# A graph network in one program: keys spread by TensorE, spans of two pieces, 128-row transfers, one-hots on ScalarE

## The edit

In the adjacency stage each row of keys is spread over the partitions by two TensorE products into PSUM, of the scaled destinations and of the sources, in the type F32R, instead of by broadcast transfers through DRAM. The filler edges behind the 53125 get distinct source columns. The spans have two pieces instead of four, over six slots instead of five; the extra rows of `h` are gathered at group 12 instead of 26 of 52; the tables of the attention's steps are made by matrix products instead of 464 small ScalarE copies. In both expert layers the indirect transfers carry 128 rows instead of 125, with spare rows in DRAM for the three that are added. In the weighted sums, ScalarE makes the one-hots as relu(1 - |column - destination|) in three activations, VectorE adds the sums straight out of PSUM, and GpSimd copies the weights.

```diff
@@ -207,27 +206,25 @@
...
-    SLOTS_A = 5
-    LEADS = [0, 4, 8, 12, 16, 20, 24, 27, 28, len(PIECES)]
+    SLOTS_A = 6
+    LEADS = list(range(0, len(PIECES) - 2, 2)) + [len(PIECES) - 2, len(PIECES)]
...
-    EARLY_ROWS = 24
-    KROWS = 4
-    AT_LAST, AT_WIDE, AT_RES, AT_BASE = 40, 52, 64, 76
+    EARLY_ROWS = 18
+    HX_GROUP = 12
+    AT_LAST, AT_WIDE, AT_RES, AT_BASE, AT_STEP = 34, 40, 46, 52, 58
...
-        key = sb("key", [RB, 2 * BE])
-        e_src = sb("esrc", [128, ET], I32)
...
-            sb(nm, [128, ET]) for nm in ("edst", "ew", "srcc", "dstc", "keyc", "row", "extra"))
+        key = sb("key", [RB, 2, 2 * BE], F32R)
+        ident_r = sb("identr", [RB, RB], F32R)
...
+        row = sb("row", [128, ET])
+        total = row
...
-        w_rest = sb("wrest", [128, ET])
-        total = row
@@ -260,21 +242,33 @@
...
-        step_blk = sb("stepblk", [1, TAB], I32)
-        base = sb("base", [128, TAB])
...
+        early = s.side_t.rearrange("p c n -> p (c n)")
+        used = [0]
+        def of_side(partitions, cols):
+            used[0] += cols
+            return early[0:partitions, used[0] - cols:used[0]]
+        w_rows, src_f, dst_f, place_no = (of_side(RB, 2 * BE) for _ in range(4))
+        e_w, w_rest, srcc, dstc, keyc, extra = (of_side(128, ET) for _ in range(6))
+        blk_no, blk_at, hit_le, hit_at = (of_side(HALF, NB) for _ in range(4))
+        base = of_side(128, TAB)
+        chosen = of_side(RB, 2 * TAB).rearrange("p (u q) -> p u q", u=2)
...
-        keys_in = [sem(f"ki{k}") for k in range(SLOTS)]
@@ -331,14 +320,17 @@
...
+            pool.wait_ge(made, 11)
+            pool.memset(s.h_mem[FIRST_SPARE:128, :], 0.0).then_inc(spare_ok, 1)
+            pool.wait_ge(spare_ok, 1)
...
-            pool.tensor_copy(w_three[:, :, 0], e_w[:, :]).then_inc(w_split, 1)
+            pool.tensor_copy(w_three[:, :, 0], e_w).then_inc(w_split, 1)
...
-            pool.tensor_tensor(w_rest[:, :], e_w[:, :], w_three[:, :, 0], ALU.subtract).then_inc(w_split, 1)
+            pool.tensor_tensor(w_rest, e_w, w_three[:, :, 0], ALU.subtract).then_inc(w_split, 1)
...
-            pool.tensor_copy(w_three[:, :, 1], w_rest[:, :]).then_inc(w_split, 1)
+            pool.tensor_copy(w_three[:, :, 1], w_rest).then_inc(w_split, 1)
...
-            pool.tensor_tensor(w_three[:, :, 2], w_rest[:, :], w_three[:, :, 1], ALU.subtract).then_inc(w_split, 1)
+            pool.tensor_tensor(w_three[:, :, 2], w_rest, w_three[:, :, 1], ALU.subtract).then_inc(w_split, 1)
@@ -355,10 +347,9 @@
...
-                if g == GROUPS // 2:
+                if g == HX_GROUP:
...
-                    pool.wait_ge(res_ok, 1)
@@ -380,12 +371,17 @@
...
-            v.tensor_copy(src_f, src_rows[:, :]).then_inc(rows_ok, 1)
+            dve.wait_ge(made, 12)
+            dve.wait_ge(rows_ok, 1)
+            link(v.scalar_tensor_tensor(out=src_f, in0=dst_f, scalar=float(N), in1=place_no, op0=ALU.is_ge,
+                                        op1=ALU.mult))
+            v.tensor_tensor(src_f, src_f, src_rows[:, :], ALU.add).then_inc(rows_ok, 1)
...
-            link(v.tensor_scalar(key[:, :], dst_f, float(N - 1), 4096.0, ALU.min, ALU.mult))
-            v.tensor_tensor(key[:, :], key[:, :], src_f, ALU.add).then_inc(key_ok, 1)
-            dve.wait_ge(made, 11)
+            v.tensor_copy(ident_r[:, :], s.ident[0:RB, 0:RB]).then_inc(key_ok, 1)
+            v.tensor_scalar(key[:, 0, :], dst_f, float(N - 1), 4096.0, ALU.min, ALU.mult).then_inc(key_ok, 1)
+            v.tensor_copy(key[:, 1, :], src_f).then_inc(key_ok, 1)
+            dve.wait_ge(made, 12)
@@ -430,11 +426,11 @@
...
             def compares(r):
-                dve.wait_ge(keys_in[r // KROWS % SLOTS], (r // KROWS // SLOTS + 1) * 16)
+                dve.wait_ge(spread, r + 1)
                 if r >= RING_S:
...
                 v.tensor_tensor(same[:, r % RING_S, :].rearrange("p (b e) -> p b e", b=EW),
-                                keys[:, r // KROWS % SLOTS, r % KROWS, :].rearrange("p (b e) -> p b e", b=EW),
+                                s.bank[r % 4][:, :].rearrange("p (b e) -> p b e", b=EW),
                                 keyc[:, r * EW:(r + 1) * EW].to_broadcast([128, EW, TE]), ALU.is_equal
@@ -478,19 +474,29 @@
...
                     dve.wait_ge(res_tr, 1)
-                    link(v.tensor_copy(blk_row[:, :], s.bank[6][0:1, 0:TAB]))
-                    link(v.tensor_tensor(node_row[:, :], q_row[:, :], blk_row[:, :], ALU.subtract))
-                    v.tensor_scalar_mul(base_row[:, :], node_row[:, :], -float(P)).then_inc(base_ok, 1)
-                    v.tensor_copy(step_blk[:, :], blk_row[:, :]).then_inc(tables_ok, 1)
-                    v.tensor_copy(s.step_node[:, :], node_row[:, :]).then_inc(tables_ok, 1)
-                    v.tensor_copy(s.step_at[:, :], s.bank[6][0:1, TAB:2 * TAB]).then_inc(tables_ok, 1)
+                    link(v.tensor_copy(blk_row, s.bank[6][0:1, 0:TAB]))
+                    link(v.tensor_tensor(node_row[:, :], q_row[:, :], blk_row, ALU.subtract))
+                    v.tensor_scalar_mul(base_row, node_row[:, :], -float(P)).then_inc(base_ok, 1)
+                    v.tensor_copy(s.step_node[:, :], node_row[:, :])
+                    v.tensor_copy(s.step_at[:, :], s.bank[6][0:1, TAB:2 * TAB]).then_inc(base_ok, 1)
                 if r == AT_BASE + 4:
                     dve.wait_ge(base_tr, 1)
-                    v.tensor_copy(base[:, :], s.bank[7][:, 0:TAB]).then_inc(tables_ok, 1)
+                    link(v.tensor_copy(base, s.bank[7][:, 0:TAB]))
+                    for u in range(2):
+                        ins = v.tensor_scalar(chosen[:, u, :], s.bank[7][0:RB, TAB:2 * TAB], block_no[:, u:u + 1], None,
+                                              ALU.is_equal)
+                    ins.then_inc(chosen_ok, 1)
+                if r == AT_STEP + 4:
+                    dve.wait_ge(steps_tr, 1)
+                    v.tensor_tensor(s.step_dst[:, :].rearrange("p (q g) -> p g q", g=G),
+                                    s.bank[6][:, 0:G * TAB].rearrange("p (g q) -> p g q", g=G),
+                                    base.unsqueeze(1).broadcast_to([128, G, TAB]), ALU.add)
+                    link(v.tensor_copy(s.step_src[:, :].rearrange("p (q g) -> p g q", g=G),
+                                       s.bank[7][:, 0:G * TAB].rearrange("p (g q) -> p g q", g=G)))
...
                 compares(r)
-                if r % 8 == 1 and r > 8:
+                if r % 8 == 0 and r > 0:
                     sums(r // 8 - 1)
@@ -573,17 +580,35 @@
...
                     pe.wait_ge(base_ok, 1)
-                    nc.tensor.matmul(s.bank[7][:, 0:TAB], s.ones[0:1, :], base_row[:, :], start=True, stop=True
-                                     ).then_inc(base_tr, 1)
+                    nc.tensor.matmul(s.bank[7][:, 0:2 * TAB], s.ones[0:1, :], step_rows[:, :, :].rearrange("p a q -> p (a q)"),
+                                     start=True, stop=True).then_inc(base_tr, 1)
+                if r == AT_STEP:
+                    pe.wait_ge(chosen_ok, 1)
+                    pe.wait_ge(base_ok, 2)
+                    for f, tab in enumerate((dst_f, src_f)):
+                        for g in range(G):
+                            for u in range(2):
+                                at = u * BE + g * TE
+                                last = nc.tensor.matmul(s.bank[6 + f][:, g * TAB:(g + 1) * TAB], tab[:, at:at + TE],
+                                                        chosen[:, u, :], start=(u == 0), stop=(u == 1))
+                    last.then_inc(steps_tr, 1)
             for r in range(RB):
-                pairs(r)
+                if r == 1:
+                    pe.wait_ge(w_split, 4)
+                if r >= 4:
+                    pe.wait_ge(compared, r - 3)
+                for f in range(2):
+                    last = nc.tensor.matmul(s.bank[r % 4][:, :], ident_r[:, r:r + 1].to_broadcast([RB, 128]),
+                                            key[:, f, :], start=(f == 0), stop=(f == 1))
+                last.then_inc(spread, 1)
+                if r > 0:
+                    pairs(r - 1)
                 blocks_to_steps(r)
+            pairs(RB - 1)
             pe.wait_ge(summed, BL // WCHUNK)
-            pe.wait_ge(tables_ok, 4)
             pe.wait_ge(h_ok, NT)
-            pe.wait_ge(cols_ok, 1)
             for i, (lo, hi) in enumerate(spans):
@@ -604,43 +629,31 @@
...
         def _(act):
-            act.wait_ge(key_ok, 1)
-            act.dma_start(s.key_dram, key[:, :]).then_inc(key_out, 16)
             act.wait_ge(cols_tr, 3)
-            nc.scalar.copy(e_w[:, :].rearrange("p (r i) -> p r i", i=EW),
+            nc.scalar.copy(e_w.rearrange("p (r i) -> p r i", i=EW),
                            s.bank[4][:, 0:ET].rearrange("p (i r) -> p r i", i=EW)).then_inc(w_in, 1)
-            act.wait_ge(key_out, 16)
-            for i in range(SLOTS):
-                spread_keys(act, i)
-            act.wait_ge(dstc_ok, 1)
```

(163 more changed lines are left out.)

9 lines of the change are left out of this document (2 added, 7 removed).

## The computation

```python
def _layernorm(x): return (x - mean(x)) / sqrt(var(x) + 1e-5)

def _L0_gnn_ref(ego, vals, W1, b1, W2, b2, rows, cols):      # rows = src, cols = dst
    side = segment_sum(vals[:, None] * ego[cols], rows, num_segments=N)
    return leaky_relu((ego + side) @ W1 + b1) + leaky_relu(ego * side @ W2 + b2)

def _L0_ffn_ref(xf, ...):            # 32 experts of 64 hidden units
    idx = argmax(xf @ router_w.T + router_b)
    return relu(relu(xf @ W1[idx] + b1[idx]) @ W2[idx] + b2[idx])

def _L1_gnn_ref(nfeat, attn_bias, Wq, Wk, Wv, Wo, src, dst):  # 8 heads of 32
    q, k, v = nfeat @ Wq.T * sqrt(32), nfeat @ Wk.T, nfeat @ Wv.T
    attn = einsum('ehd,ehd->eh', k[src], q[dst]) + attn_bias
    a = exp(attn - segment_max(attn, dst)[dst])
    a = a / segment_sum(a, dst)[dst]
    return segment_sum(v[src] * a[:, :, None], dst) @ Wo.T

def _L1_ffn_ref(x, Wg, bg, W1, b1, W2, b2):                   # 8 experts of 1024 hidden units
    top2 = top_k(x @ Wg.T + bg, 2); p = softmax(top2.scores)
    return sum(p[e] * (relu(x @ W1[e].T + b1[e]) @ W2[e].T + b2[e]) for e in top2)

x = x + _L0_gnn_ref(_layernorm(x), edge_weight, ..., src, dst)
x = x + _L0_ffn_ref(_layernorm(x), ...)
x = x + _L1_gnn_ref(_layernorm(x), edge_attr_8, ..., src, dst)
x = x + _L1_ffn_ref(_layernorm(x), ...)
```

## Baseline

| | |
|---|---|
| device time, median of 3 | 2889.52 us (2875.94 to 2927.28) |
| profiled execution: time, span | 2873.8 us, 2872.0 us |
| granted TensorE clock, mean | 0.831 |
| TensorE, VectorE, ScalarE, GpSimd busy | 1740.8, 1565.3, 776.0, 1401.5 us |
| adjacency stage: scatters start; last product | 45.0 to 596.9 us; 787.2 us |
| comparisons (L436) start | 26.2 to 250.4 us |
| 1950 to 2000 us (weighted sums): VectorE, TensorE, GpSimd, ScalarE busy | 50.00, 39.20, 41.19, 19.76 us |

### One profiled run, no edit

How to read it: one execution, slowest core, us unless ns; L and a number is a source line. 1 busy time by engine, 2 the same in 40 slices (tenths; PEclk the granted TensorE clock), 3 DMA queues, 4 the chain that set the end, 5 groups by cost and what they waited for, 6 DMA issues and landing times. The chain is left out here.

```text
span 2872.0 us, 44465 instructions
## 1 busy us (share of the span) xinstructions
PE 1740.8 (61%) x8256; PEld 1268.8 (44%) x8257; DVE 1565.3 (55%) x3108; ACT 776.0 (27%) x2302; POOL 1401.5 (49%) x1397
## 2 busy tenths in 40 slices
PE   1015345666784574766666666187776706999970
PEld 1012122222363342455555554154443605999970
DVE  3432001111384233366766666899997605888862
ACT  0200022220020111211111111033333205999960
POOL 3777777720062203277777775088886161000017
PEclk9999678888885776987887877599999757999995
DMA  9996322322312662599999998066663226666634
GB/s 368 288 355 225 90 66 65 79 69 73 76 47 89 180 198 81 176 309 313 310 315 314 312 314 283 29 193 177 177 177 99 118 70 224 231 230 230 230 117 122
DMA packets 251836, 532.95 MB, mean 186 GB/s; under 512 B 50896, under 2 KB 163535, under 8 KB 231584
## 3 DMA queue, kind: packets, MB, share of 16 engines
q1 hardware_dynamic: 157136, 324.94, 33.9%
q0 software_dynamic: 69824, 141.71, 16.7%
q10 hardware_dynamic: 24805, 65.51, 8.4%
HBM read 371.44 MB, written 160.43 MB: 185 GB/s over the span
## 5 line engine op out<-in xcount | busy, mean ns | idle before, releaser
L1664 POOL DMA_INDIRECT el_rows<-kv_dram,el_idx x464 | 443.0, 955 | 228.5 <-issue 116.7
L354 POOL DMA_INDIRECT adj_dram<-ga_row,ga_to x416 | 412.9, 992 | 165.8 <-issue 119.2
L1691 PE MATMUL bank<-at_q,el_hotT 125*128 x928 | 336.3, 498 | 186.5 <-DVE el_prod L1721 117.7
L601 PE MATMUL bank<-ga_adj,h 125*128 125x512 f32 (+1 forms) x700 | 288.3, 565 | 177.8 <-DMA ga_adj<-adj_dram 128.2
L1957 POOL TENSOR_TENSOR at_acc<-at_acc,ws_sums 125x264 f32 x232 | 285.1, 1229 | 150.7 <-ACT ws_sums L1922 91.0
L1975 PE MATMUL bank<-ws_wv,ws_hot 128*125 128x264 f32 x928 | 266.4, 413 | 79.6 <-DVE ws_wv L1940 79.6
L1691 PEld LDWEIGHTS bank<-at_q,el_hotT 125*128 125x128 f32 x928 | 205.1, 245 | 243.8 <-issue 218.0
L510 DVE TENSOR_TENSOR sideT<-sideT,bank 128x512 f32<-128x512 f32 (+1 forms) x112 | 69.0, 620 | 422.6 <-PE bank L601 421.2
L601 PEld LDWEIGHTS bank<-ga_adj,h 125*128 125x128 f32 x700 | 130.4, 197 | 329.5 <-issue 328.9
L1456 POOL DMA_INDIRECT m1b_back<-m_y_dram,m_place x50 | 61.4, 1229 | 417.6 <-PEq L1443 402.6
L1721 DVE TENSOR_TENSOR el_prod<-el_rows,bank 128x512 f32<-128x512 f32 x232 | 159.5, 687 | 167.6 <-DMA el_rows<-kv_dram,el_idx 109.0
(11 more groups left out here) (307 smaller groups left out, 2921.4 us busy)
## 6 DMA issues: line engine op xcount, KB each, us to landing
v_dram<-el_rows SPq DMA_DIRECT2D x232, 256.0 KB
ws_vals<-v_dram SPq DMA_DIRECT2D x232, 256.0 KB, 2.7
adj_dram<-zero SPq DMA_DIRECT2D x25, 1562.5 KB
ga_adj<-adj_dram ACTq DMA_DIRECT2D x25, 1367.2 KB
m1e_w2raw<-in_m_w SPq DMA_DIRECT2D x32, 1028.0 KB, 7.2
h<-in_m_w SPq DMA_DIRECT2D x32, 1024.0 KB, 5.5
sideT<-key_dram SPq DMA_DIRECT2D x24, 1024.0 KB, 11.9
m_x_dram<-zero SPq DMA_DIRECT2D x9, 1562.5 KB, 12.9
```

The source lines that it names most:

```text
L354: pool.indirect_dma_start(s.adj_dram, bass.IndirectOffsetOnAxis(to[:, b:b + 1], 0), total[:, b:b + 1], None).then_inc(landed[k], 16)
L601: last = nc.tensor.matmul(s.bank[u % BANKS][:, 0:b - a], stat, adj[0:rows, j % SLOTS_A, a:b], start=(j == lo), stop=(j == hi - 1))
L1664: pool.indirect_dma_start(rows[:, k, g, :], None, s.kv_dram, bass.IndirectOffsetOnAxis(idx[:, k // QS, col:col + 1], 0)).then_inc(landed[k ...
L1691: last = nc.tensor.matmul(s.bank[2 + k % BANKS][:, g * D:(g + 1) * D], hot_t[:, k % 2, g * TE:(g + 1) * TE], s.q[:, ds(node * D, D)], star ...
```

## A guess before measuring

The kernel was taken as a chain of stages, so what a stage loses comes off the end: 148 us (adjacency), 42 (weighted sums) and 34 (transfers) sum to 224, taking 2889.5 to 2665 us; range 2600 to 2735 us.

## Timing with the edit

The kernel now needs 10.2% less time.

The changed kernel took 2613.49 us (median of 4 runs, 2583.87 to 2639.84) against 2882.73 us before. The ratio of comparable runs is 0.8985, with a 95% interval from 0.8935 to 0.9035, so by 2882.73 us the kernel ends near 2590 us. The profiled execution has a span of 2588.4 us against 2872.0 us, 283.6 us less.

What follows compares the result with a forecast made beforehand.

Steps and rivals of the forecast that it cites:

- the three stages: Adjacency, weighted sums and the expert layers' indirect transfers: 148, 42 and 34 us less, 224 us in sum.
- the adjacency stage: Adjacency scatter and products: with spans of two in six slots the stage ends near 640 instead of 788 us, 148 less.
- the new bound of the weighted sums: Weighted sums: ScalarE's three activations, about 360, 360 and 480 ns, bound a step at 1.3 us with gaps.
- The forecast of the tail: Adjacency, behind the last scatter: two reads of 15 us and the last span of 25 to 35 us remain.
- the scatter: GpSimd's adjacency scatter waits for almost nothing, one column per 1.3 us; it may start 5 us earlier.
- the spans of four alone: Adjacency: the 190 us behind the scatter come from spans of four in five slots, with five TensorE waits totalling 159.6 us.
- The weighted sums: The 232 steps, 1.49 us each: 0.18 us less a step, 42 us less in all.
- VectorE's 917 ns for the one-hot: Weighted sums before the change: VectorE bounds the steps with 917 + 680 ns; the one-hot goes.
- The transfers: Expert layers: 150 indirect transfers go from 1.23 to 0.97 us, nearly all on GpSimd's chain, 34 us less.
- The strongest way to the other side: TensorE at half clock falls behind the scatter, ScalarE's activations take over 1.6 us a step: about 2900 us, held unlikely.
- 19 us a piece leave room even at half clock: Adjacency: a piece is multiplied in some 12 us, its 14 columns scattered in 19, so half clock should not matter.

## Review

### Why the prediction was wrong

The direction and the order of size of the three stages were right, and the main cause of the gain is the adjacency stage, whose last product starts 160.6 us earlier (626.6 instead of 787.2 us). The forecast was 224 us less, 2665 us, with 2600 us as the low end; the measured ratio of 0.8985 puts the kernel near 2590 us, and the trace shows 283.6 us less. The missing 60 us are terms that were sized too small. The step that failed is above all the new bound of the weighted sums: 1.3 us a step was forecast for ScalarE's three activations with gaps, and 1.165 us was measured, so that 75.5 us came off instead of 42.

**The main cause of the gain, the adjacency stage: 161 us, forecast 148.** GpSimd scatters the adjacency matrix and TensorE multiplies it piece by piece. Before, the last product started 190 us behind the last scatter (787.2 against 596.9 us); after, 48 us behind it (626.6 against 578.9). The forecast of the tail, two reads and a span in 40 to 50 us, was right. Missed was the scatter: it was taken to keep its pace and perhaps to start 5 us earlier, but it starts 12 us earlier (32.7 instead of 45.0 us, as GpSimd waits 15 us instead of 31 for the first sums), and ends 18 us earlier. The other 6 us are of its mean duration, 959 instead of 992 ns, less some longer waits for earlier transfers to land (25.5 instead of 14.6 us).

**Why the stage was slow was told too simply.** The forecast gave the tail to the spans of four alone. Spans of two alone, in the kernel before, did move the last product 128 us earlier. But the changed kernel with spans of four in five slots put back lost only 52 us, so the rest of the change alone is worth 109 us here. The two parts together give 161 and not 237, because both shorten the same chain of products, which can't end before the scatter's end, the last reads and the last span: the tail is 190 us before, 92 with the rest alone, 61 with the spans alone and 48 with both. What the rest of the change does can be read in the traces. The comparisons end at 209.5 instead of 250.4 us, so the products start at 211 instead of 252. In the kernel before TensorE also stood still once, for 49.3 us, for the late gather of the extra rows of `h`:

```profile
  DMA ga_hx<-h_dram,ga_xfirst: 49.3, 1
```

And there ScalarE made its small copies between the reads it issued. Its queue:

```profile
486.83 0.30 ACT L639 ACTIVATE step_dst<-ga_edst,ga_base 128x2 f32 x1 [0.35 <-issue]
487.03 0.18 ACT L641 COPY step_src<-ga_esrc 128x2 int32 x1
487.53 0.99 ACTq L655 DMA_DIRECT2D ga_adj<-adj_dram  x2
489.38 0.29 ACT L639 ACTIVATE step_dst<-ga_edst,ga_base 128x2 f32 x1 [2.18 <-issue]
```

When a span ends at 474 us, the next reads are issued at 473.8, 487.5, 501.3 and 515.1 us, 14 us apart. TensorE stands still from 474 to 511, 37 us, for the first three of them; the fourth is of the span behind. Without those copies, and with spans of four, it stands still for 24 us (395 to 419). How the 109 us divide was not run part by part. The two traces put 41 us to the earlier start, 26 to the extra rows (a wait of 49 us becomes one of 24) and 45 to the copies (the five waits behind it fall from 159.6 to 114.7 us), 112 in all.

**The weighted sums: 75.5 us, forecast 42.** This is the largest miss, 33 us. Its mechanism was right: the one-hot goes from VectorE to ScalarE, and ScalarE becomes the bound. Its size was not. The new bound was put at 1.3 us a step, from 360 + 360 + 480 ns for ScalarE's three activations and a tenth of a microsecond for gaps. Measured are 392 + 392 + 398 = 1182 ns, and the step takes 1.165 us, with no gap at all. The 250-column activation was priced by one of 256 columns out of PSUM with another bias, 487 ns, and takes 398. A run that put the one-hot back on VectorE showed the same habit of the sum: durations of 412, 685 and 425 ns make 1.52 us and the step takes 1.33, so neighbouring records overlap and need no gap added. The kernel before had shown it: VectorE's 917 + 680 ns make 1.60 us, and the step took 1.49.

**VectorE's 917 ns for the one-hot were taken for its own.** More than half of them were a wait on GpSimd. The same comparison, a stage earlier in the kernel before, takes 417 ns:

```profile
L1714 DVE TENSOR_TENSOR el_hot<-col,step_dst 128x250 f32<-128x250 f32 x232 | 96.5, 417 | 19.6 <-DMA at_logits<-in_edge_bias 10.5 <-issue 5.4 <-PE bank L1682 1.8
```

With the old weighted sums put back, the one-hot took 954 ns and the stage 341 us; with GpSimd's add cut from 264 to 8 columns, which leaves the sums of the values out, the same instruction took 411 ns and the stage 251 us. One step of the kernel before, VectorE and GpSimd alone:

```profile
2001.16 0.68 DVE L1940 TENSOR_TENSOR ws_wv<-ws_vals,ws_wv 128x512 f32<-128x512 f32 x1
2001.22 1.22 POOL L1957 TENSOR_TENSOR at_acc<-at_acc,ws_sums 125x264 f32 x1 [0.26 <-POOL at_acc L1957]
...
2001.77 0.95 DVE L1933 TENSOR_TENSOR ws_hot<-col,step_dst 128x250 f32<-128x250 f32 x1
...
2002.64 0.68 DVE L1940 TENSOR_TENSOR ws_wv<-ws_vals,ws_wv 128x512 f32<-128x512 f32 x1
2002.70 1.22 POOL L1957 TENSOR_TENSOR at_acc<-at_acc,ws_sums 125x264 f32 x1 [0.26 <-POOL at_acc L1957]
```

GpSimd's add is stretched as well, 1220 ns in the median and 737 at its shortest, and with the 0.26 us between two adds it fills the step of 1.48 us too. So the forecast was wrong to take VectorE alone for the bound of the old form: the two engines held each other up, and the add on GpSimd was the reason. The Trainium skill, page "SBUF — State Buffer", section "Who interferes with whom", says that a VectorE instruction with two inputs in SBUF contends with a GpSimd instruction that reads SBUF, and calls the ports that they share an exclusive lock; the traces agree, 954 against 411 ns. So the change gains in two ways here: it takes the add off GpSimd (stage 345 to 307 us, with the one-hot still on VectorE) and then the one-hot off VectorE (307 to 269 us). By the same section, an instruction of VectorE with at most one input in SBUF does not contend, outside its modes that use two ports. The new add, which reads its other input from PSUM, takes 423 to 433 ns in every step, but that doesn't test it: GpSimd has only a copy of 16 columns there, and VectorE's multiply, with both inputs in SBUF, keeps its 681 to 700 ns too.

**The transfers: 38.8 us, forecast 34.** The four stretches of GpSimd's indirect transfers in the expert layers went from 224.2 to 185.4 us. With 125 rows put back they took 225.3 us. The forecast's own two durations, 1.23 and 0.97 us, differ by 0.26 us, which times 150 is 39 us; it wrote 34, for "nearly all" of them, and all of them counted.

**Not in the sum at all: 8.7 us in the first experts' products.** They weren't touched, and took 102.6 us instead of 111.3, because TensorE's granted clock averaged 0.95 instead of 0.85 there. 13 + 33 + 5 + 9 make the missing 60 us.

**The strongest way to the other side did not come.** It was that short spans leave TensorE idle and at half clock, falling behind the scatter. From 400 to 600 us the granted clock was 0.74 to 0.94 in the changed kernel, and TensorE still stood idle five times between 390 and 603 us, 15 to 20 us each, until the scatters and reads of the next pieces were done. ScalarE's three activations took 1.165 us a step and not over 1.6. But the reason given for holding it unlikely, that 19 us a piece leave room even at half clock, does not hold: 12 us a piece doubled is 24. At a granted clock of 1.00 two pieces took 21.7 us (472.8 to 494.5), so at 0.50 one would take some 22 us, an estimate by doubling. What kept the pace is that the half clock did not last: the granted clock was 0.90 over the span from 448.9 to 472.7 us, which began behind an idle stretch, and 1.00 over the next.

### What to carry to other kernels

Where a chain of products follows a producer, first find the floor, the producer's end plus the reads and the products of the last span; several changes can each go most of the way to it, and their gains don't add (128 and 109 gave 161 us). Before a slow instruction is priced, compare it with the same instruction elsewhere in the same trace: 917 ns against 417 for the same 128x250 comparison was the sign of a wait on another engine. And don't add gaps to durations of back-to-back instructions without a row that shows them.

### What was not expected of the hardware

TensorE's granted clock in the first experts' products took one of three courses in kernels that don't differ there: 1.00 until the end (102.6 us), falling to 0.50 near the end (111.3 and 112.0 us), or 0.50 from beginning to end (155.9 to 157.7 us, in five variants of the kernel). Ahead of the stretch TensorE had stood still, at 0.50, in all six traces that were read there. In the slow course its records filled 10.00 of every 10 us and it stayed at 0.50, which is 1.2 GHz; in the fast one they filled 8.5 to 9.2 of every 10 us from 809 to 889 us, at 1.00, which is 2.4 GHz. The Trainium skill, page "TensorE: Matmul & The Clock Gate", Part 1, has sustained activity bring the faster level; here the records show some 147 us of it without a gap and the level stayed the slower one, and the measurement decides. What sets the course stays open. It is worth up to 55 us of a run's time, more than the transfers' whole gain, so a part of a change was judged here by its own stretch and not by the whole time.
